# Row and column groups in attention and a recurrent layer, an MoE begun inside an attention's last tiles, and routing weights spread by DMA

### What is the reference?

```python
x = x + L0_xattn(layernorm(x), ctx)   # 16 heads of 8: softmax(Q K' / sqrt(8)) V Wo, with biases
x = x + L0_ffn(layernorm(x))          # MoE: 8 experts of width 64, top 6, and a shared MLP of 128
x = x + L1_xattn(layernorm(x), ctx)   # 16 heads of 8
x = x + L1_ffn(layernorm(x))          # gated MLP of 384, activations and weights rounded to integers
x = x + L2_xattn(layernorm(x), ctx)   # recurrent layer in parallel form, 8 heads of 16:
    # log_D = cumsum(log_sigmoid(f))[s] - cumsum(...)[t] + i[t], causal
    # C = (q k' / 4) * exp(log_D - rowmax);  n = max(|sum C|, exp(-rowmax)) + 1e-6
    # h = (C / n) v, then normalised within each head
x = x + L2_ffn(layernorm(x))          # MoE: 16 experts of width 64, top 2, and a shared MLP of 128
x = x + L3_xattn(layernorm(x), ctx)   # 16 heads of 8
x = x + L3_ffn(layernorm(x))          # ternary weights, depthwise convolution, silu

# one MoE layer:
scores = softmax(x @ router_w);  topk_w, topk_idx = top_k(scores, K)
y = sum over the chosen e of topk_w[e] * (silu(x @ Wg[e]) * (x @ Wu[e])) @ Wd[e]  +  shared(x)
```

### What does the change do?

- Attention: the shifted scores use 32 rows of contraction in each of four row groups, in eight products of 256 columns a tile, and lie in two of the banks of the plain scores and the two banks of their own. Transposes and projections of a tile are issued earlier and grouped, the norm of a tile is worked three to four tiles ahead, the query blocks are half as wide.
- Recurrent layer: the query-key products use 32 rows of contraction in each of four row groups, each with two masked heads (256 columns); the value products use four column groups of 32. The division by the normaliser is folded into the epsilon of the head norm.
- MoE: the routing weights are transposed once in float32 and copied over the partitions by 24 DMAs into four buffers; the selection matrices, their matmuls, the copies out of PSUM and the split in three are gone.
- The first MoE's router and its first two chunks are issued in the last tiles of the first attention; the setup of the second attention's weights, keys and values moves from there into the MoE's chunks.

```diff
+            def spread_weights(m):
+                for gq in range(2):
+                    sp.wait_ge(S["wt_evac"], C + 2 * m.m + gq + 1)
+                    for c in range(m.routed):
+                        r = m.r0 + gq * m.routed + c
+                        sp.wait_ge(S["h_ready"], C + r + 1 - WB_SLOTS)
+                        rows = 2 * P // m.E
+                        sp.dma_start(WB[:, r % WB_SLOTS, :], WTs[rows * c:rows * c + rows, gq, :].unsqueeze(1).to_broadcast(
+                            [rows, P // rows, GT * P])).then_inc(wb_landed[r % WB_SLOTS], 16)
+
+            for m in moes:
+                spread_weights(m)
...
-                        pool.wait_ge(S["wb_evac"], C + r + 1)
+                        pool.wait_ge(wb_landed[r % WB_SLOTS], 16 * (r // WB_SLOTS + 1))
                         pool.wait_ge(S["down_done"], C + Q - 1)
-                        g.tensor_tensor(H[:, Q % 2, :], HU[:, r % 2, :], WB[:, r % 2, :], ALU.mult).then_inc(S["h_ready"], 1)
+                        g.tensor_tensor(H[:, Q % 2, :], HU[:, r % 2, :], WB[:, r % WB_SLOTS, :], ALU.mult).then_inc(S["h_ready"], 1)
...
-                    for st in range(2):
-                        qt = T.at(XT[:, :, :].rearrange("p g (t d) -> p (g t) d", d=P), off).unsqueeze(1).to_broadcast([P, 4, P])
-                        g.tensor_tensor(QM[:, k, st], qt, hm8[:, 4 * st:4 * st + 4].unsqueeze(2).to_broadcast([P, 4, P]),
-                                        ALU.mult).then_inc(S["qm_ready"], 1)
+                    qt = T.at(XT[:, :, :].rearrange("p g (t d) -> p (g t) d", d=P), off).unsqueeze(1).to_broadcast([P, 2, P])
+                    g.tensor_tensor(QM[:, k], qt, pair[:, :].unsqueeze(2).to_broadcast([P, 2, P]),
+                                    ALU.mult).then_inc(S["qm_ready"], 1)
...
-                    s.activation(flat(PTs[:, k, r]), SKQ[:, :], ACT.Exp, scale=ATT_SCALE).then_inc(S["exp_done"], 1)
+                    s.activation(flat(PTs[:, k, r]), [NAT[:, 0:1024], SKQ[:, :]][r], ACT.Exp, scale=ATT_SCALE).then_inc(S["exp_done"], 1)
...
+                    if beside:
+                        beside.router_exp(0)
+                        beside.silu(0)
+                        beside.silu(1)
+                    ot(Tile(7))
+                    if beside:
+                        beside.wt(0)
...
+                def decay(T, st, off=0):
+
+                    n, k = T.t + off, (T.k + off) % 2
+                    act.wait_ge(S["arg_done"], C + 2 * n + st + 1)
+                    act.wait_ge(S["cc_ready"], C + 2 * n + st - 3)
                     for j in range(4):
                         h = 4 * st + j
-                        last = s.activation(DD[:, st, j, :], SC[st][:, j * P:(j + 1) * P], ACT.Exp,
+                        last = s.activation(DD[:, k, h, :], [OB, MK][st][:, j * P:(j + 1) * P], ACT.Exp,
                                             bias=T.at(atok, off)[:, h:h + 1])
                     last.then_inc(S["dd_ready"], 1)
...
-                def wb(q):
-                    if q % m.chunks == m.routed:
-                        return
-                    r = m.r(q)
-                    act.wait_ge(S["wb_done"], C + r + 1)
-                    act.wait_ge(S["h_ready"], C + r - 1)
-                    s.activation(WB[:, r % 2, :], MK[:, :], ACT.Copy).then_inc(S["wb_evac"], 1)
...
+                def decayed(T, st, off=0):
+
+                    n, k = T.t + off, (T.k + off) % 2
+                    dve.wait_ge(S["qk_done"], C + 2 * n + st + 1)
+                    dve.wait_ge(S["dd_ready"], C + 2 * n + st + 1)
+                    dve.wait_ge(S["pvl_done"], C + 2 * n + st - 3)
+                    hs4 = slice(4 * st, 4 * st + 4)
+                    qk = NAT[:, 1024 * st:1024 * st + 1024].rearrange("p (i x) -> p i x", i=2)[:, :, 0:2 * P]
+                    v.scalar_tensor_tensor(CC[:, k, hs4].rearrange("p (i g) s -> p i (g s)", i=2), qk, 0.25,
+                                           DD[:, k, hs4].rearrange("p (i g) s -> p i (g s)", i=2),
                                            ALU.mult, ALU.mult).then_inc(S["cc_ready"], 1)
...
-                    steps.mark(v.reciprocal(nri[:, :], nrm2[:, :]))
-                    steps.settle()
+                    steps.mark(v.tensor_tensor(hq[:, :, :], hc[:, :, :], hc[:, :, :], ALU.mult))
+                    steps.mark(v.scalar_tensor_tensor(nrm_sq[:, :], nrm2[:, :], LN_EPS, nrm2[:, :], ALU.mult, ALU.mult))
+                    steps.settle()
+                    steps.mark(v.tensor_reduce(hv[:, :], hq[:, :, :], AX.X, ALU.add))
+                    steps.mark(v.tensor_tensor(hw[:, :], hc[:, :, :].rearrange("p h d -> p (h d)"), nw[:, :], ALU.mult))
                     if before:
                         finish_mean(T, off - 1)
-                    steps.mark(v.tensor_tensor(hb[:, :, :], o[:, :, 0:16], b16(nri), ALU.mult))
-                    steps.settle()
-                    steps.mark(v.tensor_reduce(hs[:, :], hb[:, :, :], AX.X, ALU.add))
-                    steps.settle()
-                    steps.mark(v.scalar_tensor_tensor(hc[:, :, :], b16(hs), -1 / 16, hb[:, :, :], ALU.mult, ALU.add))
-                    steps.settle()
-                    steps.mark(v.tensor_tensor(hq[:, :, :], hc[:, :, :], hc[:, :, :], ALU.mult))
-                    steps.mark(v.tensor_tensor(hw[:, :], hc[:, :, :].rearrange("p h d -> p (h d)"), nw[:, :], ALU.mult))
-                    steps.settle()
-                    dve.wait_ge(S["hrs_ready"], C + n)
-                    steps.mark(v.tensor_reduce(hv[:, :], hq[:, :, :], AX.X, ALU.add))
-                    steps.settle()
-                    v.tensor_scalar(hve[:, :], hv[:, :], 1 / 16, LN_EPS, ALU.mult, ALU.add).then_inc(S["hve_ready"], 1)
+                    steps.settle()
+                    v.scalar_tensor_tensor(hve[:, :], hv[:, :], 1 / 16, nrm_sq[:, :], ALU.mult, ALU.add).then_inc(S["hve_ready"], 1)
...
-                    steps.mark(v.tensor_tensor(w32[:, :, 0:E], pp[:, :, 0:E], RR[:, :, 0:E], ALU.subtract))
-                    steps.settle()
-
-                    dve.wait_ge(S["w3t_done"], C + n)
-                    steps.mark(v.tensor_copy(W3[:, :, 0:E], w32[:, :, 0:E]))
-                    steps.settle()
-                    steps.mark(v.tensor_tensor(wr1[:, :, 0:E], w32[:, :, 0:E], W3[:, :, 0:E], ALU.subtract))
-                    steps.settle()
-                    steps.mark(v.tensor_copy(W3[:, :, E:2 * E], wr1[:, :, 0:E]))
-                    steps.settle()
-                    steps.mark(v.tensor_tensor(wr2[:, :, 0:E], wr1[:, :, 0:E], W3[:, :, E:2 * E], ALU.subtract))
-                    steps.settle()
-                    v.tensor_copy(W3[:, :, 2 * E:3 * E], wr2[:, :, 0:E]).then_inc(S["w3_ready"], 1)
+                    dve.wait_ge(S["wt_done"], C + n)
+                    v.tensor_tensor(w32[:, :, :].rearrange("p t (e c) -> p t e c", e=E), pp[:, :, 0:E].unsqueeze(3).to_broadcast([P, GT, E, P // E]),
+                                    RR[:, :, 0:E].unsqueeze(3).to_broadcast([P, GT, E, P // E]), ALU.subtract).then_inc(S["w_ready"], 1)
...
-                def shifted(T, r):
+                def shifted(T):
 
                     n, k = N0 + T.t, T.k
-                    pe.wait_ge(S["qz_ready"], C + 2 * n + r + 1)
-                    if r == 0:
-                        pe.wait_ge(S["kl_ready"], C + n + 1)
-                    pe.wait_ge(S["exp_done"], C + 2 * n + r)
-                    for i in range(2):
-                        rows = slice(64 * i, 64 * i + 64)
-                        mm(B[4 + i][:, :], KL[rows, k, r], QZ[rows, r].rearrange("p j q -> p (j q)"), start=True,
-                           stop=True).then_inc(S["skq_done"], 1)
+                    pe.wait_ge(S["kl_ready"], C + n + 1)
+                    pe.wait_ge(S["exp_done"], C + 2 * n)
+                    pe.wait_ge(S["ot_evac"], C + N0 + max(T.t - 1, 0))
+                    pe.wait_ge(S["max_ready"], C + 2 * n + (3 if T.has(1) else 2))
+                    for r in range(2):
+                        pe.wait_ge(S["qz_ready"], C + 2 * n + r + 1)
+                        for i in (0, 2, 1, 3):
+                            rows = slice(32 * i, 32 * i + 32)
+                            last = mm(B[4 * (i % 2) + i // 2][:, 2 * P * r:2 * P * (r + 1)], KL[rows, k, r],
+                                      QZ[rows, r].rearrange("p j q -> p (j q)"), start=True, stop=True)
+                            if r == 1:
+                                last.then_inc(S["skq_done"], 1)
...
                 def body(T):
-                    turn(T)
+                    if T.has(1):
+                        scores(T, 1)
+                    if a == 0 and T.first:
+                        setup_v(0, 0)
+                    if T.has(3):
+                        xt(T, 3)
+                    if T.has(2):
+                        q(T, 2)
                     if T.has(-2):
                         ot(T, -2)
-                    if T.has(1):
```

(179 more changed lines are left out.)

464 lines of the change are left out of this document (220 added, 244 removed).

### What did one profiled run look like?

How to read it: one execution, slowest core, us unless ns; L and a number is a source line. 1 busy time by engine, 2 the same in 40 slices (tenths; PEclk the granted TensorE clock), 3 DMA queues, 4 the chain that set the end, 5 groups by cost and what they waited for, 6 DMA issues and landing times. The chain is left out here.

```text
span 503.1 us, 8758 instructions
## 1 busy us (share of the span) xinstructions
PE 416.6 (83%) x2693; PEld 245.3 (49%) x2698; DVE 323.4 (64%) x828; ACT 220.9 (44%) x464; POOL 203.7 (40%) x376
## 2 busy tenths in 40 slices
PE   6799988798799875648976978759999889977965
PEld 4355445355354454238973644525555535536343
DVE  4468863657878646798535588774236478765864
ACT  2255445534354432761324644244333345442666
POOL 3445551246455327051140477441427555523000
PEclk8699999899999998976987999875999999995986
DMA  6920000000000000000000000000000000000001
GB/s 179 224 67 2 0 1 2 0 0 2 2 2 0 0 2 1 1 0 0 1 1 0 2 0 1 1 1 0 0 1 1 0 1 2 0 3 1 0 0 44
DMA packets 16787, 6.87 MB, mean 14 GB/s; under 512 B 8025, under 2 KB 16622, under 8 KB 16750
## 3 DMA queue, kind: packets, MB, share of 16 engines
q1 hardware_dynamic: 16750, 6.41, 5.1%
HBM read 5.88 MB, written 0.52 MB: 13 GB/s over the span
## 5 line engine op out<-in xcount | busy, mean ns | idle before, releaser
L719 ACT ACTIVATE arena<-bank_skq 128x1024 f32<-128x1024 f32 x48 | 49.1, 1024 | 50.1 <-PE bank_skq L1812 50.1
L1487 DVE TENSOR_REDUCE q_tok_max<-bank_nat 128x8 f32<-128x1024 f32 x48 | 56.3, 1215 | 4.7 <-PE bank_nat L1789 4.7
L1812 PE MATMUL bank_skq<-arena 64*128 64x512 f32 x192 | 54.2, 640 | 1.2 <-ACT arena L719 1.2
L558 POOL TENSOR_TENSOR arena<-arena 128x512 f32<-128x512 f32 x24 | 32.2, 1343 | 52.6 <-DVE arena L1620 28.3
L1620 DVE TENSOR_TENSOR arena<-arena,bank_nat 128x512 f32<-128x512 f32 x24 | 16.3, 687 | 39.6 <-ACT arena L807 33.0
L807 ACT ACTIVATE arena<-bank_nat 128x512 f32<-128x512 f32 x28 | 16.7, 597 | 51.0 <-PE bank_nat L1956 51.0
L1955 PE MATMUL bank_nat<-xn_group_feat,w_gate 128*128 128x512 f32 x56 | 33.0, 676 | 0.0
L1956 PE MATMUL bank_nat<-xn_group_feat,w_up 128*128 128x512 f32 x56 | 32.2, 659 | 0.0
L490 POOL TENSOR_TENSOR arena<-k_feat,headmask 128x512 f32<-128x512 f32 x24 | 26.1, 1087 | 13.1 <-PE bank_nat L1789 11.0
L515 POOL COPY v_placed<-v_tok 128x64 f32<-128x64 f32 (+1 forms) x48 | 9.9, 242 | 48.9 <-PE bank L1827 39.2
L1827 PEld LDWEIGHTS bank<-arena,v_placed 128*32 128x32 f32 x768 | 20.2, 112 | 18.7 <-issue 16.4
(11 more groups left out here) (344 smaller groups left out, 967.4 us busy)
## 6 DMA issues: line engine op xcount, KB each, us to landing
x_res<-in_x_dram SPq DMA_DIRECT2D x2, 256.0 KB, 3.0
ctx_tok<-in_ctx_dram SPq DMA_DIRECT2D x2, 256.0 KB, 3.3
t_nat<-in_L_ffn_w_dram SPq DMA_DIRECT2D x2, 256.0 KB
w_gate<-in_L_ffn_Wg_dram SPq DMA_DIRECT2D x1, 512.0 KB, 4.2
w_up<-in_L_ffn_Wu_dram SPq DMA_DIRECT2D x1, 512.0 KB, 5.1
w_down<-in_L_ffn_Wd_dram SPq DMA_DIRECT2D x1, 512.0 KB, 4.2
w_gate<-in_L_ffn_w_gate_dram SPq DMA_DIRECT2D x1, 256.0 KB, 3.1
w_up<-in_L_ffn_w_up_dram SPq DMA_DIRECT2D x1, 256.0 KB, 3.6
```

The source lines that it names most:

```text
L558: g.tensor_tensor(H[:, Q % 2, :], HU[:, r % 2, :], WB[:, r % 2, :], ALU.mult).then_inc(S["h_ready"], 1)
L719: s.activation(flat(PTs[:, k, r]), SKQ[:, :], ACT.Exp, scale=ATT_SCALE).then_inc(S["exp_done"], 1)
L1487: last = v.tensor_reduce(top, sc, AX.X, ALU.max)
L1812: mm(B[4 + i][:, :], KL[rows, k, r], QZ[rows, r].rearrange("p j q -> p (j q)"), start=True, stop=True).then_inc(S["skq_done"], 1)
```

### How fast was the old version?

| what | value |
|---|---|
| time, median of 3 runs (lowest to highest) | 506.58 us (503.38 to 509.02) |
| the profiled execution's own time, and its span | 504.91 us, 503.1 us |
| busy: TensorE matmul, VectorE, ScalarE, GpSimd | 416.6, 323.4, 220.9, 203.7 us |

### Faster or slower?

Change in run time: -10.2%.

With the change the kernel takes 451.81 us (median of 4 runs, 449.79 to 454.38), against 504.98 us (median of 4 runs) for the kernel before beside it. The ratio is 0.8983, with a 95% interval from 0.8885 to 0.9081: 10% faster, 53 us, where 38 us were forecast. The ratios in this document leave out executions more than 1.5% above the fastest of their kernel, among them the profiled execution of the first experiment (483.7 us, 8 us above its median), of which therefore only the steady tiles are compared. The profiled execution took 451.97 us, its span is 449.8 us.

A forecast was written before the change was run, and what follows sets the result against it. The prediction took TensorE as the limit in the attention tiles and expected ScalarE to hold the changed recurrent tiles. Attention 15 us, recurrent 10, MoE 9 and 4 net sum to 38 us: 506.6 to about 468 us, range 449 to 488.

The forecast's parts named there:

- Attention, forecast 15 us: Attention tiles: TensorE is the limit, loses 1.1 us a tile in 24 tiles, about 0.65 us of it gained.
- a ring of 4.4 us: Attention tile, shared banks: row maximum 1.2 us, shifted scores 1.1, exponential 1.0, scores 1.1, before any latency.
- a tile for at most 6 us: Attention in the kernel before: ten exponentials, five tiles, pass in 30 us, so at most 6 us a tile.
- The sum: Whole kernel: the gains of all stages add to 38 us, from 506.6 to about 468 us.
- Recurrent layer, forecast 10 us: Recurrent tiles: 6.0 us to 4.8 us; TensorE sheds 3.1 us, then ScalarE holds the tile, VectorE's head chain as long.
- MoE layers, forecast 13 us: MoE layers: 9 us from 24 spread matmuls and the weights' splitting, 4 us net from beginning the first MoE early.
- 4 us net: First MoE begun in the drain hides router waits, while the second attention's setup moves into the MoE: 4 us net.
- The strongest way to the other side: DMAs late, 1 us a chunk, and half clock in attentions and recurrent tiles: about 515 us; slower by over 1%, chance 0.03.
- the limits that it did: Recurrent tile after the change: ScalarE's 2.9 us of exponentials and about 1.1 us of copies, VectorE's head chain as long.

The follow-up runs named there:

- the first experiment: The kernel before with TensorE's products cut short (shifted scores, query-key and value products, spreads) and nothing reordered: 475.63 us, ratio 0.9421 to the kernel before.

### Why was the prediction right in its direction and short in its size?

The main cause of the measured 53 us is that TensorE has less to do, above all in the attentions and the MoE layers, where its own time is the limit. With the saved products put back as repeats, in the new order, the kernel took 486.7 us in place of 451.8, so 35 of the 53 us return: 15 in the attentions, 7 in the MoE layers, 9 in the recurrent layer and the rest elsewhere. The 9 are too many, as the repeats kept TensorE busy there for 12.0 us in two tiles, and the kernel before for 11.1 us. With the products cut short in the kernel before and nothing reordered it took 475.6 us in place of 504.6, 29 us. The rest is TensorE's other products issued closer together in the attention tiles, VectorE no longer held by GpSimd in the recurrent tiles (with GpSimd's products there cut short in the kernel before, and nothing else changed, it took 497.7 us in place of 503.6), and what no run took apart.

- **Attention, forecast 15 us, measured 25 us.** The forecast said that TensorE is the limit and that 1.1 us of its work go from each tile. Both held. It then took 0.45 us off that, leaving 0.65 us a tile, since banks are now shared and row maximum, shifted scores, exponential and scores form a ring of 4.4 us. This is the step that failed. The steady tile took 6.3 us, and 5.1 us after, a gain of 1.2 us, where 0.65 us were forecast. With the shifted scores cut by 0.85 us in the kernel before, or lengthened by 0.86 us in the kernel after, a tile moved by 0.88 and 0.85 us, so their 1.11 us count in full. The shared banks did cost something: over three tiles TensorE waited 0.37 us a tile for them, where it had been idle for 0.18 us. What the forecast put at nothing is that the tile's other products, grouped and issued earlier, took TensorE 0.39 us less a tile, and that more than paid for the wait. This is read from the traces of the two kernels; no run changes the order of issue alone. The forecast also took a tile for at most 6 us, from ten exponentials in the 30 us from 150 us on; that window reaches into the end of the attention, where the exponentials of two tiles lie 6.0 and 5.9 us apart. The sum did not use this length. The 25 us are not 24 times 1.2, as the outer tiles gain less and the first attention's last tiles now hold part of the MoE: with the MoE begun behind it, this attention took 43.6 us and not 48.5. The Trainium skill, in "TensorEngine Tiling (Array Packing)", section "Key Properties", says that tiles of the array load weights and multiply in parallel. The trace agrees: eight records of 640 ns each on four row groups take 1.14 us.
- **Recurrent layer, forecast 10 us, measured 12.5 us.** The size was near and the mechanism wrong. The forecast saw a tile of 6.0 us bound by TensorE, going to 4.8 us bound by ScalarE. The steady tile was 6.74 us and went to about 5.5 us, and in the kernel before neither engine sets it. With the query-key and value products cut to a quarter the old tile stayed at 6.74 us. With GpSimd's masked products cut from 512 to 128 elements, and all of TensorE's work left, it fell to 5.57 us. What set it, as read from the trace, is a ring of VectorE and GpSimd: the head variances, GpSimd's power of 1.64 us, the next heads. In the kernel before, two VectorE operations of this ring waited for GpSimd's products, 1.4 us a tile: an operation on 8 elements took 1.00 us. From the first add to `x` to the last one the layer lost 7.0 us, and 4.8 of them came with the short GpSimd products alone; with a product of 1.39 us added to each tile of the kernel after, 4.3 us came back, and with a memset of 1.38 us none. The other 2.2 us were not taken apart. The remaining 5.5 us lie ahead of the first add, where TensorE's work does count: cut in the kernel before, this stretch went from 16.0 to 11.8 us, and put back in the kernel after, from 10.5 to 17.9 us.
- **MoE layers, forecast 13 us, measured 13.7 us.** The forecast counted 9 us for 24 spread matmuls of 0.41 us and the splitting of the weights, and 4 us net for beginning the first MoE in the attention's last tiles. In the second MoE a chunk lost 0.52 us; put back there, 0.35 us of TensorE work a chunk cost 0.35 us. Beginning the first MoE early was worth 3.7 us by itself: with it begun behind the attention the kernel took 455.5 us. It hardly shows in the first MoE, which became only 2.0 us shorter: its chunks take 3.5 us, against 3.1 us before and 2.6 us in the second MoE, as they now carry the setup of the next attention. That cost was inside the forecast's net, and the 3.7 us do not contain it, so the agreement of 13 and 13.7 us is in part luck.
- **The strongest way to the other side** was that DMAs land late and that the emptier TensorE is granted half clock, for 515 us in all. The first did not come: with the 24 DMAs and their waits taken away the kernel took 451.4 us. The second did come in part: in the recurrent layer the granted clock fell from 0.91 to 0.69, with stretches at 0.50, which is 1.2 GHz. In 5 us at a clock of 0.96 TensorE was busy for 2.28 us, and the next 5 us were granted 0.50. One tile at half clock took 6.04 us; the same tile took 5.46 us at a clock of 1.00 in a run whose only change was a memset on GpSimd. Over the layer it cost little: 48.9 us at 0.69, against 48.3 us at 0.80 in that run.
- **Left out of the forecast** were the quantised MLP and the ternary MLP, -2.7 and +1.1 us. They were not taken apart. In runs of the kernel after that differ only elsewhere the quantised stage lay between 80.4 and 85.9 us, so neither is a result.

451.8 us lies inside the range of 449 to 488 us, close to its edge. The step that made the forecast short is the 0.45 us a tile taken off for the shared banks, with nothing counted for the closer issue of the other products. The attentions carry 10 of the 15 us that were missing. In the recurrent layer the forecast came near by luck, since the contention that it did not see stood in place of the limits that it did.

### What carries over to other kernels?

Take a tile's length from the spacing of one event in the steady middle of a stage, not from a count in a window that may reach into its end. When the order of issue changes, expect products that stay the same to cost TensorE another time, here 0.39 us less of a tile. When an operation on a few elements takes a microsecond, look at what GpSimd does at that moment: if it reads SBUF and the VectorE operation has two tensor operands there, shorten the GpSimd operation or move it. And before a stage is said to be bound by its busiest engine, cut that engine's work in the old kernel and see if the tile moves: in the recurrent layer of the kernel before TensorE was busy for 52 of 61 us, 11.1 of 13.5 us in two steady tiles, and did not set the tile.

### What did the runs show of the hardware?

- A VectorE operation with both operands in SBUF waits for a GpSimd product that has begun: 0.16 us of work on 8 elements lasted 1.22 us beside a product of 1.39 us, and 0.16 us beside a memset of 1.38 us. The Trainium skill, in "SBUF — State Buffer", section "Who interferes with whom", says that a VectorE instruction with two SBUF inputs contends with a GpSimd instruction that reads SBUF and not with one that only writes it. Both runs agree with it, the product and the memset.
- A recurrent tile kept 5.47 us though GpSimd got a memset of 1.38 us more to do in it. GpSimd's busy time in the layer rose from 23.4 to 31.3 us at no cost; the same 31.3 us with a product in place of the memset made the tile 6.5 us.
- The work put back kept the clock up: with each saved product issued several times the recurrent layer was granted 1.00, against 0.69 without them, and still it was slower, 58.1 against 48.9 us. A full clock bought by more work is no gain by itself.
